# Eight half-steps of a balancing on VectorE instead of ten, and small moves in the orders of an attention stage

### Which function is being tuned?

```python
# layer 2: n = 4 streams; the "balancing" is this, on 4 x 4 matrices, one for each of 8 images
M = exp(H_tilde)
for _ in range(20):
    M = M / sum(M, axis=-1); M = M / sum(M, axis=-2)      # two half-steps, 40 in all
out = mean over streams of (M_diagonal * x + H_post * conv3x3(H_pre * x))

# layer 3: causal attention on layer-normed tokens, 8 heads of 64, 8 images of 256 tokens
q, k, v = split(t @ w_qkv)
t = t + concat(softmax(mask(q @ k.T * 64 ** -0.5)) @ v) @ w_proj
# layers 4 to 6: experts (8, top 2), windowed gate, experts (16, top 2)
```

### What does the change do?

VectorE does 8 half-steps of the second balancing instead of 10, GpSimd 32 instead of 30, with two more reciprocals on VectorE inside the steps. Of VectorE's own, half-step 4 comes before the convolution is added and half-step 5 between the remainders of the first two queries. The second residuals of pairs 2 and 3 come right after the copy of `cB`, ahead of the query remainder of the same fills. The value copies of steps 20 and 30 come before the copy of the probabilities. The third chunk is centred before the fills of step 29, and its norm's last part is done at step 34 instead of 32.

```diff
-DVE_HALVES = 10
+DVE_HALVES = 8
 POOL_HALVES = tuple(min(40, DVE_HALVES + 2 * s - (s > 3) - (s > 4)) for s in range(19))
-MID_INVERSE, END_INVERSE = [s for s in range(17) if s != 4], [s for s in range(15) if s != 3]
+MID_INVERSE, END_INVERSE = [s for s in range(18) if s != 4], [s for s in range(16) if s != 3]
...
             for s in range(STEPS + 1):
+                if s == 30:
+                    project(("v", 4, 0))
                 if s < STEPS:
...
                     ins.then_inc(probs_ready, 1)
+                if s == 20:
+                    project(("v", 3, 0))
                 if s >= 1:
                     copy_probs(s - 1)
                 if s < STEPS:
                     for name in attention_fills(s):
-                        if name[0] in ("q", "v"):
+                        if name[0] in ("q", "v") and (s, name[2]) not in ((20, 0), (30, 0)):
                             project(name)
...
             half_steps(1, 2, 4)
             ln_evac("yA", 0)
+            half_steps(1, 4, 5)
             add_conv(2)
             add_conv(3)
...
                 if name[0] == "q":
                     query_remainders(name)
-            half_steps(1, 4, DVE_HALVES)
+                    if name[2] == 0:
+                        half_steps(1, 5, 6)
+            half_steps(1, 6, DVE_HALVES)
             take_tokens(1)
...
                         dve.wait_ge(misc_free, FILL["cB", 0] + 1)
+                        second_residual(2)
+                        second_residual(3)
...
+                if s == 29:
+                    ln_center(3)
                 if s >= 1:
                     take_fills(s - 1)
-                if s == DIAG_AT + 1:
-                    second_residual(2)
-                    second_residual(3)
...
-                if s in (2, 21, 29):
-                    ln_center({2: 1, 21: 2, 29: 3}[s])
+                if s in (2, 21):
+                    ln_center({2: 1, 21: 2}[s])
                 if s in (3, 22, 30):
                     ln_variance({3: 1, 22: 2, 30: 3}[s])
-                if s in (5, 24, 32):
-                    ln_out({5: 1, 24: 2, 32: 3}[s], False)
+                if s in (5, 24, 34):
+                    ln_out({5: 1, 24: 2, 34: 3}[s], False)
```

### What did one profiled run look like?

The page is one execution under the profiler, slowest core; times in us unless marked ns, Lnnn a source line. Parts: engine busy times, 40 slices in busy tenths (PEclk is TensorE's granted clock), DMA queues, the critical chain, the costliest instruction groups (busy, mean ns, idle before and its releaser), DMA issues.

```text
span 476.7 us, 9083 instructions
## 1 busy us (share of the span) xinstructions
PE 437.0 (92%) x2982; PEld 303.7 (64%) x2982; DVE 348.0 (73%) x1090; ACT 282.1 (59%) x677; POOL 174.8 (37%) x304
## 2 busy tenths in 40 slices
PE   6998999999878988979999999999998888898996
PEld 4786777766467887969898954344444544445553
DVE  5288989867777657886988864637667879887673
ACT  3478766533557877747788876765674243343441
POOL 4400002203134563382884333415351354443441
PEclk9999999999989998979999999999999989999899
DMA  7300000000400000012120004112112122132141
GB/s 178 149 2 2 1 1 0 1 2 0 89 3 1 1 2 1 2 36 55 41 49 2 2 3 152 56 40 69 44 44 87 52 65 72 45 112 79 54 137 25
DMA packets 13567, 20.94 MB, mean 44 GB/s; under 512 B 4592, under 2 KB 6384, under 8 KB 13008
## 3 DMA queue, kind: packets, MB, share of 16 engines
q1 hardware_dynamic: 12896, 19.92, 14.8%
q10 hardware_dynamic: 624, 0.43, 0.3%
HBM read 19.62 MB, written 0.72 MB: 43 GB/s over the span
## 4 chain that ended last, share of the span: by engine, by line
PE 63%; DVE 19%; issue 6%; ACT 6%; POOL 3%; DMA 1%; SPq 0%; DVEq 0%; ACTq 0%; POOLq 0%
PE PS L2189 14%; PE PS L1885 7%; PE PS L1923 6%; PE PS L2200 5%; PE PS L2211 5%; PE PS L1944 3%; PE PS L2109 2%; PE PS L2121 2%; PE PS L2012 2%; PE PS L1843 2%; DVE QL L1477 2%; PE PS L2027 2%; DVE score_arena L1586 2%; PE PS L2059 2%; DVE prod L1332 1%
## 5 line engine op out<-in xcount | busy, mean ns | idle before, releaser
L2189 PE MATMUL PS<-YTs,WH 64*128 64x512 f32 x192 | 79.5, 439 | 1.1 <-ACT VV L1071 0.7
L2189 PE MATMUL PS<-YX,WH 64*128 64x512 f32 x192 | 79.5, 438 | 0.0
L735 POOL TENSOR_TENSOR pr<-pr 128x512 f32<-128x512 f32 x38 | 49.1, 1291 | 68.2 <-DVE pr L1639 42.3
L968 ACT ACTIVATE score_arena<-score_arena,nmx 128x128 f32<-128x128 f32 (+1 forms) x128 | 56.9, 446 | 22.4 <-DVE nmx L1586 21.9
L1071 ACT ACTIVATE VV<-PS 128x512 f32<-128x512 f32 x64 | 35.3, 594 | 46.9 <-PE PS L2189 46.8
L2189 PEld LDWEIGHTS PS<-YTs,WH 64*128 64x128 f32 x192 | 36.3, 189 | 29.9 <-ACT VV L1071 11.4
L1024 ACT ACTIVATE stage<-PS,wk 128x512 f32<-128x512 f32 x64 | 40.8, 684 | 21.6 <-PE PS L2189 21.4
L1752 DVE TENSOR_TENSOR stage<-VV,PS 128x512 f32<-128x512 f32 x64 | 41.7, 682 | 15.8 <-ACT VV L1071 10.1
L908 ACT ACTIVATE st_mem<-PS 128x512 f32<-128x512 f32 x72 | 36.9, 609 | 19.4 <-PE PS L1923 19.3
L2121 PE MATMUL PS<-cst,score_arena 128*128 128x128 f32 x192 | 34.1, 288 | 6.2 <-ACT score_arena L968 5.8
L2109 PE MATMUL PS<-YTs,QH 128*128 128x128 f32 (+1 forms) x128 | 39.0, 329 | 0.0
(11 more groups left out here) (280 smaller groups left out, 1130.0 us busy)
## 6 DMA issues: line engine op xcount, KB each, us to landing
QH<-gate_store SPq DMA_DIRECT2D x96, 128.0 KB, 2.9
stage<-in_wexp SPq DMA_DIRECT2D x6, 512.0 KB, 6.1
wk<-in_w SPq DMA_DIRECT2D x1, 1034.0 KB, 8.3
wa<-in_wat SPq DMA_DIRECT2D x1, 768.0 KB, 6.5
cst<-in_consts SPq DMA_DIRECT2D x1, 483.0 KB, 5.1
out<-X SPq DMA_DIRECT2D x14, 32.0 KB, 1.9
wc<-in_w SPq DMA_DIRECT2D x2, 183.5 KB, 5.1
score_arena<-in_wcv SPq DMA_DIRECT2D x2, 144.0 KB, 5.2
```

Of the source, the lines that this page charges most:

```text
L735: nc.gpsimd.tensor_tensor(acc[:, c % 2], acc[:, c % 2], weighted[:, u % 2], ALU.add).then_inc(acc_added, 1)
L968: ins = nc.scalar.activation(PR[:, s % 3, cols], MS[:, s % 3, cols], ACT.Exp, bias=nmx[:, s % 3, qt:qt + 1], scale=-1.0, accum_out=rsum[:, ...
L2189: ins = mm(PS[:, banks[i], :], w[hs, m, tiles[i] * P:(tiles[i] + 1) * P], ys[i][hs, cs], start=(k == 0), stop=(k == 2))
```

### What were the times without the change?

| what | value |
|---|---|
| time, median of 3 | 480.04 us (478.22 to 480.06) |
| the profiled execution: its own time, its span | 478.49 us, 476.7 us |
| PE, DVE, ACT, POOL busy over the span | 437.0, 348.0, 282.1, 174.8 us |
| granted clock, mean | 0.977 |
| copy of the probabilities (L953, ACT), mean | 471 ns |
| 118 to 136 us: PE, DVE busy of 18 us | 13.95, 13.45 us |
| 171 to 188 us: PE, DVE busy of 17 us, granted clock | 14.49, 10.89 us, 0.91 |

### Faster or slower?

The kernel now needs 2.3% less time.

| | before | after |
|---|---|---|
| time, median | 479.52 us of 4 runs (478.22 to 480.06) | 468.43 us of 4 runs (467.36 to 468.53) |
| ratio, 95% interval | | 0.9767 (0.9741 to 0.9794) |
| the profiled execution: its own time, its span | 478.49 us, 476.7 us | 467.36 us, 465.6 us |
| granted clock, mean | 0.977 | 0.994 |

The change made the kernel 11.1 us faster.

The account below looks back on a forecast made before the run. The prediction took TensorE to bound attention over most of its length, held up by another engine in the opening and steps 18 to 21. Its terms, -2.3 + 0.6 - 1.1 - 0.4 = -3.2 us, gave 476.8 us, range 474.5 to 479.3 us.

Parts of the forecast that it names:

- The opening shrinks by 2.3 us: Before the first masking: of VectorE's six back-to-back half-steps, two go to GpSimd and two into VectorE's waits, -2.3 us.
- 0.6 us more in steps 15 to 18: Balancing: 0.3 us for two new half-steps in steps 15 to 17, 0.3 us for its trace just before step 18.
- 1.1 us back at steps 18 to 21: Residuals free ahead of the query copy wait, value copy 0.47 us earlier; 1.1 of TensorE's 1.80 us wait regained.
- the same order: At step 30: the order used at steps 18 to 21 was to give 0.4 us.
- Moving the third chunk's norm is neutral: Third chunk's norm: moving it was taken to cost and gain nothing, so it added no term to the sum.
- The clock: Whole kernel: a different placing of the granted clock's lower stretches may take or add time; no size given.
- The gain should arrive at the end: After the changed places: TensorE fills what follows, so the 3.2 us should reach the kernel's end, clock placing excepted.
- The strongest way to lose: Step 18: added exchanges delay the trace, TensorE idles, its clock then falls for some microseconds; about 482 us.

Follow-up runs that it names:

- only the first half of the change at steps 29 and 30: Kernel before with the third chunk centred ahead of step 29's fills and step 30's value copy ahead of the probability copy: 477.51 us against 478.70, ratio 0.998.

### Why was the prediction wrong in size?

The prediction said: faster, by 3.2 us, the sum of four terms. The kernel went from 479.52 to 468.43 us, 11.1 us faster, ratio 0.9767 (0.9741 to 0.9794). The direction was right; the size was not.

**Main cause.** The largest part, 5.0 us, comes from two changes that brought it only together: the third chunk's centring and the value copy of step 30 moved forward, and the last part of that chunk's norm moved from step 32 to 34. The forecast priced them at 0.4 us and at nothing. Attention's steps 29 to 37 took 25.66 us before and 20.67 us after. In the kernel before with only these two changes they took 20.66 us, and the kernel ran in 473.86 us against 478.73 us, ratio 0.9897 (0.9860 to 0.9935). With one of the two without the other the stretch is about as long as before:

| steps 29 to 37, us | norm's last part at step 32 | at step 34 |
|---|---|---|
| centring and value copy in the old order | 25.66 | 26.77 * |
| in the new order | 25.52; 25.95 * | 20.66; 20.67 * |

Those with a star also have the new opening and the new order of steps 18 to 20. Each figure is one trace. The old order with the norm at step 32 was traced once more, in a kernel changed only in steps 18 to 20, and took 24.10 us there, as the clock came back sooner. The times of the whole kernel agree: the first of the two changes alone gave ratio 0.998 (0.9950 to 1.0011) against 0.9897 for both, and taking it out of the changed kernel gave 0.9928 (0.9901 to 0.9955) against 0.9767. The norm's move alone on the kernel before was not run.

Two waits lay one behind the other. TensorE stood 3.00 us at step 30 for a value copy, which ScalarE could do only after exponentials that waited for VectorE's masking. At step 32 VectorE stood for a power that GpSimd makes only after 5.7 us of splitting weights; it waits in its own queue, and the masking behind it waits with it. Take away the first alone and the second grows from 0.35 to 3.46 us. With the clock at 1.00 in both, steps 29 to 32 took 13.92 us with TensorE's wait merely filled and 13.70 us with it removed.

**The terms, one by one.**

- *The opening shrinks by 2.3 us*, with two half-steps to GpSimd and two into waits of VectorE: right. From the second batch's last addition of the convolution to the first masking VectorE took 7.00 us before and 4.73 us after, 2.27 us less; step 1 starts 2.41 us earlier.
- *0.6 us more in steps 15 to 18* for two more exchanges with GpSimd and the balancing's trace that now comes late: half of it, 0.32 us.
- *1.1 us back at steps 18 to 21* from the residuals in VectorE's wait and the earlier value copy: the mechanism was right, and the term too small. Steps 19 to 23 are 2.24 us shorter. The order gave 1.0 us (0.81 in step 19, 0.19 in step 21). The other 1.22 us are step 22, from 3.07 us at a granted clock of 0.54 to 1.85 us at 1.00; that the clock is their whole cause was not isolated. With only this part changed the trace of the fastest of ten executions shows the same (2.25 us), though the kernel's median moved by no more than its uncertainty, ratio 0.9972 (0.9936 to 1.0009).
- *0.4 us at step 30 by "the same order"*: wrong. The term was carried over from step 20 without looking at step 30. There TensorE's wait was 3.00 us long, and moving the centring ahead of a wait for the query copy took another 1.18 us out of step 29; but without the norm's move all of it was lost again at step 32.
- *"Moving the third chunk's norm is neutral"*: this is the step that failed outright. With everything else changed and only the norm back at step 32, steps 29 to 37 took 25.95 us instead of 20.67, and the kernel 475.86 us in its one execution, against 468.43. The forecast did not look up what the norm waits for at step 32. In the rows of before the answer looked small (0.35 us), as the slow TensorE hid it.
- *The clock* was left outside the sum ("except what a different placing of the granted clock's lower stretches takes or adds"). Part of it can be shown. With TensorE's wait of step 30 filled by useless products and nothing else changed, the clock stayed at 1.00, steps 29 to 37 took 23.80 us instead of 25.66, and the kernel ran in 476.01 us against 478.70, ratio 0.9945 (0.9919 to 0.9970). So of the 5.0 us between these traces, 1.9 are the clock and 3.1 the two waits. The 3.1 us compare two traces at 1.00 throughout; the 1.9 us are one outcome, and with the 24.10 us above the clock cost only 0.3 us.
- *The gain should arrive at the end*: it did, with 1.66 us on top, and that part is not shown to be the change's. From the start of step 63 to the end the profiled executions took either 202.3 to 202.4 us or 203.8 to 204.0 us, whatever had been changed. The short one was seen in the changed kernel, but also with only the first half of the change at steps 29 and 30, and with TensorE's wait filled; the long one in the kernel before, but also in four changed ones, the one with both changes at steps 29 to 34 among them. The difference goes with the clock: up to the last 15 us of this part it falls once in each of the three short ones and twice in each of the five long ones. The kernel before falls at 390 and at 441 us of its span, the changed one only at 430 us. These are windows of the same work in the two, where only the first falls:

```profile
390.00:392.00 2.00, 2.00 (x11) 1.58 (x13) 0.96 (x4) 0.26 (x1) 1.28 (x1) 0.50 0.74 211
```

```profile
380.54:382.54 2.00, 2.00 (x15) 1.22 (x16) 1.23 (x4) 1.02 (x2) 1.29 (x1) 1.00 0.64 190
```

So as far as these traces tell, the 1.66 us are luck; without them the change is worth about 9.4 us, an estimate from 11.1 less 1.7. Which of the two the other executions took is in no trace.

The strongest way to lose that was named, the clock falling after a wait for the trace at step 18, did not occur: the clock is 1.00 through steps 17 to 22.

### What carries over to other kernels?

A wait that shows as 0.35 us behind a slow stretch can be 3.5 us once the stretch is fast: before pricing a move as neutral, look up what each moved instruction waits for and when that is done, not how long the wait is today. A stretch held by two waits in series can, as here, pay almost nothing for removing one of them, so try such moves together as well as singly. Behind a long wait of TensorE count also what it does afterwards at the lower clock, as a range: here up to 1.2 us behind a wait of 1.80 us, and 0.3 to 1.9 us behind one of 3.00 us. And before a part of a gain is put down to a change, look whether kernels without the change show it too.

### What did the runs show of the hardware?

**Useless work can pay.** With twelve 128x128 products put into a wait of TensorE the kernel took 476.01 us instead of 478.70, ratio 0.9945 (0.9919 to 0.9970), about 2.6 us less. In the traces 1.9 us of it lie right behind the wait, where the granted clock stayed at 1.00 instead of falling to 0.50; how often it falls there without the products was not counted. By the Trainium skill, "TensorE: Matmul & The Clock Gate", section "What's actually happening", "the default state is throttled, and activity releases the throttle", with two levels only. The traces agree: the windows that lie wholly inside a stretch of one clock show 0.50 or 1.00.

**The same work can meet the clock differently.** From 376 to 390 us of the kernel before and from 366.5 to 380.5 us of the kernel after, TensorE did the same matmuls at the same spacing. The clock then fell to 0.50 in the first and not in the second. The old order of steps 29 to 37 likewise took 25.66 us at a mean clock of 0.87 in one kernel and 24.10 us at 0.93 in another. Whether, and for how long, the clock falls behind a wait is not settled by the instructions around it alone.

**The same VectorE instruction takes longer beside GpSimd's work.** The product of a 128x256 tile with itself took 0.42 us at 121.36 us of the kernel before, while GpSimd had only operations of a few elements on 8 partitions, and 0.96 us at 206.34 us, under GpSimd's weight split. The two residuals took 0.87 us together before, with GpSimd idle, and 1.32 us after, when they fell beside GpSimd's sum over the attention heads. The product under the weight split:

```profile
206.34 0.96 DVE L1413 TENSOR_TENSOR Y<-Y 128x256 f32<-128x256 f32 x1
```

By the Trainium skill, "SBUF — State Buffer", section "SBUF: two separate sides", VectorE instructions with two inputs in SBUF and GpSimd instructions that read SBUF exclude each other on a shared pair of ports for a whole instruction. These rows agree with that; no run here changed GpSimd's work to show it.
